# Expert numbers in packed registers, and a copy that moves from VectorE to ScalarE

## The diff under test

The expert numbers of four tiles are packed into one word of 20 bits on VectorE: tile t is field t // 24 of word t % 24. TensorE loads the 24 words once, ahead of the loop, and in the loop works out each tile's address from its word by a shift, a mask and a product. The copy from `po` to `hT` goes from VectorE to ScalarE, between its tanh and its copy of the turned rows.

```diff
+NW = -(-NT // 4)
...
-            breg = [[pe.alloc_register(f"base{i}_{j}") for j in range(WR)] for i in range(2)]
+            word = [pe.alloc_register(f"base{j}") for j in range(NW)]
             base = {}
             pe.wait_ge(s_regs, 2)
+            for i in range(0, NW, 12):
+                pe.load(word[i:i + 12], regs[0:1, 4 * NW + i:4 * NW + i + 12])
+            word = [pe.snap(r, min_val=0, max_val=NE ** 4 - 1) for r in word]
             pe.wait_ge(s_acc, NB)
             for t in range(NT + 6):
-                if Q * t % WR == 0 and t < NT:
-                    w = min(WR, Q * (NT - t))
-                    half = breg[Q * t // WR % 2]
-                    pe.load(half[:w], regs[0:1, Q * (NT + t):Q * (NT + t) + w])
-                    for j in range(w // Q):
-                        base[t + j] = [pe.snap(half[Q * j + k], min_val=0, max_val=768 * (NE - 1)) for k in range(Q)]
+                if t < NT:
+                    field = (word[t % NW] >> 5 * (t // NW)) & 31
+                    base[t] = [pe.snap(field * 768, min_val=0, max_val=768 * (NE - 1))]
...
-                    dve.tensor_scalar(rw_[:, 1, :], eq[:, 1, :], 768.0, 768.0 * (NE - 1), ALU.mult, ALU.min)
+                    dve.tensor_scalar(rw_[:, 1, :], eq[:, 1, :], 1.0, NE - 1.0, ALU.mult, ALU.min)
...
+                        dve.tensor_copy(ecol[0:1, :], p[0:1, 0:4 * NW]).then_inc(*own.up())
+                        dve.wait_ge(*own.now())
+                        for k in range(2, -1, -1):
+                            o = regs[0:1, 4 * NW:5 * NW] if k == 0 else ecol[0:1, NW * k:NW * k + NW]
+                            i = dve.scalar_tensor_tensor(out=o, in0=ecol[0:1, NW * (k + 1):NW * (k + 2)], scalar=float(NE),
+                                                         in1=ecol[0:1, NW * k:NW * k + NW], op0=ALU.mult, op1=ALU.add)
...
-                for n in at(t, 4, 1, NT):
-                    if n >= 2:
-                        dve.wait_ge(s_yp, n - 1)
-                    dve.wait_ge(s_hP, n + 1)
-                    dve.tensor_copy(hT[n % 2], po[:, 0:128]).then_inc(s_hT, 1)
...
                     act.activation(th[n % 3][:, 0, :], cl[n % 3][:, 0:128], ACT.Tanh, scale=0.5).then_inc(s_t, 1)
+                for n in at(t, 4, 1, NT):
+                    if n >= 2:
+                        act.wait_ge(s_yp, n - 1)
+                    act.wait_ge(s_hP, n + 1)
+                    act.activation(hT[n % 2], po[:, 0:128], ACT.Copy).then_inc(s_hT, 1)
                 for n in at(t, 0, 1, NT):
...
                     act.activation(xgT[n % 3], xbanks[n % 2][:, 0:256], ACT.Copy).then_inc(s_gT, 1)
```

More of the change, by code:

```diff
@@ L222, in build @@
         pk4 = sb("pk4", [128, NB, KT])
-        regs = sb("regs", [1, 2 * Q * NT], I32)
+        regs = sb("regs", [1, 5 * NW], I32)
         stage = sb("stage", [128, 4, ROW])
@@ L231, in build @@
         rw_ = carve([128, 2, Q])
+        ecol = carve([128, 4 * NW])
         tq = carve([128, 4, 4])
@@ L497, in tensor_program @@
                     for k in range(Q):
-                        i = pe.transpose(p[0:1, NT * k:NT * k + NT], rw_[0:NT, m, k:k + 1], ident[0:NT, 0:NT])
+                        i = pe.transpose(p[0:1, 0:4 * NW], rw_[0:4 * NW, m, k:k + 1], ident[0:4 * NW, 0:4 * NW])
                     i.then_inc(s_rwP, 1)
@@ L952, in vector_program @@
                 for m in at(t, T_DVE["te"], 1, 2):
+                    p = place["regs", m]
                     dve.wait_ge(s_rwP, m + 1)
-                    dve.tensor_copy(regs[0:1, Q * NT * m:Q * NT * m + Q * NT].rearrange("o (t q) -> o q t", q=Q),
-                                    place["regs", m][0:1, 0:Q * NT].rearrange("o (q t) -> o q t", q=Q)).then_inc(s_regs, 1)
+                    if m == 0:
+                        dve.tensor_copy(regs[0:1, 0:4 * NW], p[0:1, 0:4 * NW]).then_inc(s_regs, 1)
+                    else:
+                        dve.tensor_copy(ecol[0:1, :], p[0:1, 0:4 * NW]).then_inc(*own.up())
[4 more added lines that the diff above has]
+                                                         in1=ecol[0:1, NW * k:NW * k + NW], op0=ALU.mult, op1=ALU.add)
+                            if k:
+                                i.then_inc(*own.up())
+                                dve.wait_ge(*own.now())
+                            else:
+                                i.then_inc(s_regs, 1)
             key4 = key[:, :, 0:KT]
```

## The program it belongs to

```python
x = x + xattn0(layernorm(x), ctx)            # long convolution by FFT
x = x + low_rank_experts(layernorm(x))
x = x + xattn1(layernorm(x), ctx)            # quantized cross attention
x = x + ffn1(layernorm(x))

def ffn1(flat):                              # E = 32, K = 4, I = 128
    scores = sqrt(softplus(flat @ router_w.T))
    _, idx = top_k(scores + expert_bias, K)
    topv = take_along_axis(scores, idx, axis=1)
    topv = topv / topv.sum(-1)
    for e in range(E):                       # probs: topv put in its column
        g = clip(flat @ gate_w[e].T, -7, 7)
        u = clip(flat @ up_w[e].T, -7, 7)
        out += probs[:, e] * ((silu(g) * u) @ down_w[e].T)
    return out + shared_expert(flat)
```

## Baseline

| what | before |
|---|---|
| time, median of 3 runs | 776.68 us (773.65 to 780.56) |
| the profiled execution | 783.03 us, span 781.2 us |
| TensorE busy | 600.9 us (77%) |
| VectorE busy | 511.7 us (65%) |
| ScalarE busy | 356.5 us (46%) |
| GpSimd busy | 376.5 us (48%) |
| mean granted clock of TensorE | 0.893 |
| the copy to `hT`, L980, VectorE | 95 times, 27.6 us busy, 290 ns each |

### Its profile

One profiled execution on the slowest core, in us unless ns is written; L12 is line 12 of the kernel. 1 busy time (PEld: TensorE's weight loads), 2 busy tenths in 40 slices (PEclk: granted clock), 3 DMA queues, 4 the chain that ended last, 5 costly groups with the idle time before them and its releaser, 6 DMA issues.

```text
span 781.2 us, 14111 instructions
## 1 busy us (share of the span) xinstructions
PE 600.9 (77%) x4045; PEld 480.6 (62%) x4045; DVE 511.7 (65%) x1554; ACT 356.5 (46%) x1010; POOL 376.5 (48%) x526
## 2 busy tenths in 40 slices
PE   1579999999789888789986684681689898898930
PEld 1578777877567677678754452570567676676810
DVE  1647767778887667875668436671367684555787
ACT  1013556566746456635687454420234353443510
POOL 6687654654534778623372025332145453444550
PEclk9999999999989999889998675596799998989975
DMA  8999999999999433101343924952344343434669
GB/s 292 237 352 350 349 349 347 344 341 323 333 342 328 129 114 115 37 27 36 92 142 116 396 93 142 328 183 77 110 130 130 110 144 115 151 102 130 189 236 297
DMA packets 135674, 159.37 MB, mean 204 GB/s; under 512 B 15184, under 2 KB 124880, under 8 KB 135344
## 3 DMA queue, kind: packets, MB, share of 16 engines
q1 hardware_dynamic: 113312, 113.90, 47.7%
q10 hardware_dynamic: 14656, 23.20, 8.4%
q0 software_dynamic: 7632, 21.37, 7.5%
HBM read 54.73 MB, written 104.24 MB: 203 GB/s over the span
## 4 chain that ended last, share of the span: by engine, by line
PE 31%; SPq 29%; DMA 14%; issue 10%; DVE 8%; POOL 4%; ACT 3%; ACTq 0%; DVEq 0%; POOLq 0%
SPq L1347 26%; PE ps L605 8%; PE pS L577 5%; DMA stage<-xn_rows 3%; DMA expert_rows<-stage,ixl 3%; DMA expert_rows<-stage 3%; PE pc L556 2%; POOL y_rows L1320 2%; DMA stage<-in_pad 2%; DMA y_rows<-tk,work 2%; SPq L1330 2%; DVE xs L1040 2%; PE ps L522 2%; PE pS L536 2%; DMA work<-y_rows 1%
## 5 line engine op out<-in xcount | busy, mean ns | idle before, releaser
L1320 POOL DMA_INDIRECT y_rows<-tk,work x95 | 96.8, 1019 | 112.4 <-ACT tk L1228 95.0
L556 PE MATMUL pc<-arena,tk 128*128 128x128 f32 x768 | 104.3, 289 | 16.7 <-DVE arena L773 9.6
L556 PEld LDWEIGHTS pc<-arena,tk 128*128 128x128 f32 x768 | 97.6, 203 | 19.8 <-DVE arena L773 13.3
L605 PE MATMUL ps<-arena,work 128*128 x380 | 104.6, 400 | 0.2 <-ACT work L1223 0.2
L1296 POOL TENSOR_TENSOR arena<-arena 128x512 f32<-128x512 f32 x64 | 89.8, 1420 | 11.1 <-ACT arena L1101 11.0
L1310 POOL DMA_INDIRECT expert_rows<-stage,ixl x64 | 63.9, 998 | 59.0 <-DMA stage<-xn_rows 41.8
L577 PE MATMUL pS<-arena,tk 128*128 x190 | 64.9, 425 | 20.9 <-issue 18.5
L1166 ACT ACTIVATE work<-pS,work 128x128 f32<-128x128 f32 x256 | 72.8, 373 | 11.0 <-DVE work L791 10.5
L972 DVE TENSOR_SCALAR work<-ps 128x256 f32<-128x256 f32 x95 | 40.2, 423 | 54.3 <-PE ps L605 51.5
L605 PEld LDWEIGHTS ps<-arena,work 128*128 128x128 f32 x380 | 69.3, 203 | 6.7 <-issue 0.6
L1218 ACT ACTIVATE tk<-work 128x128 f32<-128x128 f32 x95 | 29.4, 310 | 84.0 <-DVE work L972 67.2
(11 more groups left out here) (273 smaller groups left out, 1411.0 us busy)
## 6 DMA issues: line engine op xcount, KB each, us to landing
expert_rows<-stage SPq DMA_DIRECT2D x32, 2176.0 KB, 20.7
work<-expert_rows SPq DMA_DIRECT2D x95, 130.0 KB
arena<-in_w ACTq DMA_DIRECT2D x8, 1536.0 KB, 13.3
stage<-xn_rows SPq DMA_DIRECT2D x64, 136.0 KB
xn_rows<-xnD ACTq DMA_DIRECT2D x16, 512.0 KB
work<-y_rows SPq DMA_DIRECT2D x16, 512.0 KB, 5.1
tk<-in_tk SPq DMA_DIRECT2D x1, 2048.0 KB, 9.4
out<-xs SPq DMA_DIRECT2D x16, 128.0 KB, 2.8
```

The source lines that it names most:

```text
L556: i = pe.matmul(pv, tk[:, h, 128 * d:128 * d + 128], kvv[:, ci, :, :].rearrange("p b (i h j) -> p (b i) h j", i=8, h=8)[:, :, hl, :], star ...
L605: i = pe.matmul(p[U * k:U * k + U, 0:256], xgT[n % 3][:, 128 * c + U * k:128 * c + U * k + U], arena[:, 256 * c:][:, bass.ds(e, 256)], sta ...
L1320: pool.indirect_dma_start(out=Yr, out_offset=bass.IndirectOffsetOnAxis(ap=xg[n % NX][:, 256:257].bitcast(U32), axis=0), in_=y[n % 4], in_o ...
```

## Forecast, written ahead of the run

The prediction took TensorE's expert loop, with its pauses for register loads, to set the time: 776.7 - 17 (loads) - 10 (clock) + 4 (register operations), some 754 us. It predicted 753 us, range 740 to 770.

## On the chip

Faster: a run takes 3.9% less time than it did.

| what | before | after |
|---|---|---|
| time, median | 776.3 us (773.65 to 780.56) | 746.86 us (745.49 to 747.51) |
| ratio | | 0.9613, 95% interval 0.9568 to 0.9659 |
| the profiled execution | 783.03 us, span 781.2 us | 747.51 us, span 745.7 us |
| TensorE busy | 600.9 us | 588.2 us |
| VectorE busy | 511.7 us | 488.0 us |

The kernel is 29.4 us faster. The profiled execution of the kernel before was a long one of its kind, so the two spans differ by 35.5 us. The loop itself is read from the lines of one instruction in each trace, the turning of the activations, which occurs once for each of the 95 tiles (durations, then first and last start). First the kernel before, then the changed one.

A forecast was written before the change was run, and what follows sets the result against it.

The forecast's parts named there:

- The pauses themselves: Expert loop on TensorE: five register loads of some 3.4 us go, 17 us; the 24 loads ahead, 5 us, cost nothing.
- The clock: Expert loop, after each of five pauses: slow clock costs about 2 us each, 10 us in all, which the change wins back.
- The copy: Copy to `hT` on ScalarE after the tanh: begins at 640.69 instead of 640.63, VectorE's chain shorter; together counted as nothing.
- The register operations: Shift, mask and product per tile on TensorE's queue: mostly hidden behind running products, charged 0.04 us a tile, 4 us.
- The feared slower end: Expert loop: three unhidden operations a tile at 0.21 us each cost 60 us, kernel about 810 us; slower by over 1%: 0.06.

## Afterwards

### Why the prediction was right

The main cause is that TensorE no longer stops to load registers inside the loop. With the packed words alone, and the copy left on VectorE, the kernel took 753.28 us against 777.21: 23.9 us, most of the 29.4 us by which the whole change was faster. The steps of the prediction, one by one:

- The pauses themselves. It was said that five loads of 16 registers cost 3.4 us each, 17 us, and that the loads ahead of the loop cost nothing. In the trace the five load instructions run for 4.1 to 4.5 us each, 1.6 of them behind running products, and each leaves TensorE standing for 3.2 to 3.6 us. With them gone, the waits before the down product that the chain of waits cannot name fall from 18.5 us to 0.5 us. TensorE's first wait for gathered rows, inside which the new loads run, is 21.6 us long against 22.8. Right. Only the 5 us put on the 24 new loads, 0.21 us a register, was too much: they took 1.9 us, which changed nothing.
- The clock. It was said that the slow clock behind each pause costs 2 us, 10 us in all. TensorE ran at a granted clock of 1.00 ahead of the pause at 646 us, stood still for 3.35 us, and came back at 0.50, 1.2 of 2.4 GHz; behind all five pauses the lost share of the clock adds up to 10.0 us in the profiled execution. The Trainium skill's page "TensorE: Matmul & The Clock Gate", in Part 1 on the clock gate, says that the clock follows how busy the engine has been recently and stands at either half or full speed; the rows agree, 0.50 behind this pause and 1.00 ahead of it. With 8 registers in each load, in the kernel before, the pauses fell to 1.0 us on average, the clock stood at 1.00 throughout the loop, and the kernel took 764.2 us: 13.0 us less, of which the shorter pauses explain 6 (five pauses of 3.4 us make 17, and eleven made 10.9). The rest, some 7 us, is left for the clock, and 23.9 less 17 comes to the same. So by estimate the clock cost some 7 us in a median run and 10 in the profiled one: the step was right in kind, right in size for the profile, and 3 us too large for the median.
- The copy. It was said that the copy's move is worth nothing: 0.06 us later after the tanh, against a shorter chain on VectorE. This step failed. With the copy moved alone the kernel took 773.14 us, 4.1 us less; moved on top of the packed words it brought 753.28 - 746.86 = 6.4 us. The loop became shorter by 6.7 us in the first case (190.0 to 183.3) and by 6.2 us in the second (162.9 to 156.7). The kernel with the copy moved alone also ran at a lower mean clock than the one before (0.892 against 0.896, medians of its runs), which fits its smaller gain but was not tested. Where the extra list work of every second tile made VectorE's clip and multiply late, the copy behind them came 0.62 us after the turning instead of 0.38; such a tile took 1.90 us, and with the copy on ScalarE it takes 1.64 to 1.66. A steady tile went from 1.67 to 1.64 us as well, for a reason that stays open. The copy is also not late behind the tanh: it starts 0.24 us after the tanh starts (706.19 to 706.43), though the tanh is shown as 0.31 us long. The step had let the copy wait for the whole of that shown length.
- The register operations. The prediction charged 0.04 us a tile, 4 us, for working out the address in the loop. With the packed words alone a steady tile took 1.67 us (681.16 to 682.83 in its timeline), against 1.66 before: they cost nothing that can be read, so the charge was 4 us too large. That they could cost something is shown too: six more of them a tile made the kernel 9.6 us slower. The feared slower end, three operations at 0.21 us each, was far off.

The sum was 754 us and the forecast 753; measured were 746.86. In medians the packed words brought 23.9 us, where 17 for the loads and 10 for the clock less 4 for the register operations make 23. That these two agree so well is partly luck: a clock 3 us too dear and operations 4 us too dear nearly cancel. What separates forecast and result is the copy, 6.4 us instead of 0. (23.9 and 6.4 make 30.3 and not 29.4, because the kernel before took 777.21 us beside the experiments and 776.3 beside the changed kernel.)

### What to carry to other kernels

Where an engine's own queue stops to load registers inside a tight loop, price the stop by the chain of waits, by the load instructions under their own line, and by the clock of the stretch behind it; loading packed values once, in a stretch where the engine waits anyway, and unpacking them with a few register operations costs little as long as those fit behind running work. Shorter loads help as well where the start of each is hidden: half as many registers in a load brought 13.0 us here. In a pipeline of engines, look at where a short copy stands in its engine's order, not only at how long it takes: work in front of it that is late makes it late. When the next instruction of an engine can start before the one ahead is shown to end, measure start to start.

### What the runs showed that was not expected

Half as many registers in a load gave less than a third of the pause (1.0 us against 3.4), because nearly every load in the loop starts 1.6 us before the products that are still running end.

The price of a register is not one number. Loads of 16 and of 8 took 0.24 to 0.31 us a register, the two loads of 12 in the changed kernel 0.07 and 0.09. Standing ahead of the loop is not the reason, as the first load of 16 stood there too and was no shorter than 4.1 us. The loads also differ in how many registers they take and in where the numbers lie; which of these matters was not tried.

Equal pauses left different clocks: in the kernel with the copy moved alone, 3.35 us of standing still was followed by 0.50, and 3.36 us by 1.00. It fits that kernels with the long pauses spread by 7.5 us from run to run (773.66 to 781.14, 13 runs) and by 6.3 us (771.08 to 777.38, 10 runs), and those without by 2.0 to 3.0 us (four runs each; the first four of the kernel before spread by 6.9). That the clock is what spreads them was not tested by itself.
